# Edge attention: scores three groups ahead, the next lap's scores turned amid the sums, each slot summed before a bank is cleared

## The edit

On VectorE, group 3 is weighed straight after it is scored, the scans of the turned scores come ahead of both halves of the next-but-one lap's first multiplication, and that lap's first scoring comes behind the maxima. On TensorE the next lap's scores are turned ahead of the sums of group 2, the end values are spread between its halves, and the turning of the maxima and the product of the drops stand ahead of the sums of group 3. ScalarE takes the drop's exponential ahead of the first move of group 3 and the others between its first and second move. Each slot sums first, then waits for the move and clears the next bank; `bring_down` waits for the last clear of the lap before in place of its sum.

```diff
--- before.py
+++ after.py
@@ -955,10 +955,12 @@
                 act.wait_ge(first_far, lap + 1)
                 act.activation(node_hot[:], node_hot[:], ACT.Relu, bias=1.0, scale=-1.0).then_inc(first_marked, 1)
 
+            def drop_factor(i, par):
+                act.wait_ge(dropped, 2 * i + par + 1)
+                act.activation(drop[:, 1:2], drop[:, 0:1], ACT.Exp).then_inc(drop_exp, 1)
+
             def exps(i, par):
                 lap = 2 * i + par
-                act.wait_ge(dropped, lap + 1)
-                act.activation(drop[:, 1:2], drop[:, 0:1], ACT.Exp).then_inc(drop_exp, 1)
                 act.wait_ge(below_made, lap + 1)
                 act.activation(shown_exps, below[:].rearrange("p h s -> p s h"), ACT.Exp).then_inc(exps_shown, 1)
                 act.activation(kv[:, par].rearrange("p g j w -> p (g j) w")[:, :, 2 * F:2 * F + HEADS],
@@ -969,9 +971,13 @@
                     stage_lap(*following(i, par, 2))
                 for g in range(RING):
                     after = RING * (left + 1) - 1 - g
+                    if left and g == RING - 1:
+                        drop_factor(*following(i, par, 1))
                     move_out(i, par, g, 0)
                     if after >= 7:
                         measure_hot(*ahead(i, par, g, 7))
+                    if left and g == RING - 1:
+                        exps(*following(i, par, 1))
                     move_out(i, par, g, 1)
                     if after >= 7:
                         mark_hot(*ahead(i, par, g, 7))
@@ -981,8 +987,6 @@
                     if after >= 1:
                         copy_turned(*ahead(i, par, g, 1))
                     move_out(i, par, g, 3)
-                if left:
-                    exps(*following(i, par, 1))
 
             stage_lap(0, 0)
             stage_lap(0, 1)
@@ -992,6 +996,7 @@
             copy_turned(0, 0, 0)
             mark_first(0, 0)
             act.wait_ge(cleared, 2)
+            drop_factor(0, 0)
             exps(0, 0)
             act.wait_ge(banks_cleared, 1)
             edge_laps(act, turn)
@@ -1093,7 +1098,7 @@
 
                 lap = 2 * i + par
                 bank = dve.snap(lap_reg, min_val=0, max_val=BANKS - 1)
-                wait(dve, summed, LAP * lap)
+                dve.wait_ge(banks_cleared, LAP * lap + 1)
                 dve.wait_ge(rescale_d, RESCALE_STEPS * lap + 2)
                 sums = ps_sum[:, bass.ds(bank * BANK, F)].rearrange("p (h d) -> p h d", d=DH)
                 dve.tensor_tensor(sums, sums, rescale[:].unsqueeze(2).to_broadcast([P, HEADS, DH]),
@@ -1111,35 +1116,33 @@
                 bring_down(i, par)
                 for g in range(1, RING):
 
-                    far = left > 1 or (left and g < last)
                     if left:
                         score_group(*nxt, g)
-                    if g == last:
-                        weigh_group(i, par, g)
-                    if far:
+                    if left and g < last:
                         multiply_half(*ahead(i, par, g, RING + 1), 0)
-                    if left and g == last:
-                        own_ends(*nxt)
-                    if far:
                         multiply_half(*ahead(i, par, g, RING + 1), 1)
-                    if g < last:
-                        weigh_group(i, par, g)
+                    weigh_group(i, par, g)
                 if left:
+                    own_ends(*nxt)
                     spread_own(*nxt)
                 if left > 1:
-                    score_group(*following(i, par, 2), 0)
+                    multiply_half(*following(i, par, 2), 0, 0)
                 if left:
                     candidates(*nxt)
                     ends_max(*nxt)
                     maxima(*nxt)
                 if left > 1:
-                    multiply_half(*following(i, par, 2), 1, 0)
+                    multiply_half(*following(i, par, 2), 0, 1)
                 if left:
                     drop_rows(*nxt)
                     keep_last(*nxt)
+                if left > 1:
+                    score_group(*following(i, par, 2), 0)
+                if left:
                     take_rescale(*nxt)
                     take_maxima(*nxt)
                 if left > 1:
+                    multiply_half(*following(i, par, 2), 1, 0)
                     multiply_half(*following(i, par, 2), 1, 1)
 
             dve.memset(kv[:, :, :, :, RW - 1:RW], 1.0).then_inc(cleared, 1)
@@ -1215,10 +1218,11 @@
                     own = pe.snap(own_regs[j], min_val=0, max_val=BANKS - 1)
                     after = pe.snap(next_regs[j], min_val=0, max_val=BANKS - 1)
 
-                    wait(pe, moved_out, GS * n + j - 1)
-                    clear_bank(after)
                     pe.matmul(ps_sum[:, bass.ds(own * BANK, AW)], hot_m[:, g % 2, j, :], kv[:, par, g, j, F:RW],
                               start=False, stop=True, skip_group_check=True).then_inc(summed, 1)
+
+                    wait(pe, moved_out, GS * n + j - 1)
+                    clear_bank(after).then_inc(banks_cleared, 1)
 
             def sum_group(i, par, g):
                 sum_half(i, par, g, 0)
@@ -1247,33 +1251,35 @@
 
             def turn(i, par, left):
                 nxt = following(i, par, 1)
-                for g in range(RING - 1):
+                last = RING - 1
+                for g in range(last):
                     after = RING * (left + 1) - 1 - g
                     if g > 0:
                         steer(i, par, g)
                     if g > 0 and after >= PICK_AHEAD:
                         pick_half(*ahead(i, par, g, PICK_AHEAD), 0)
                         pick_half(*ahead(i, par, g, PICK_AHEAD), 1)
+                    if left and g == last - 1:
+                        turn_score(*nxt)
                     sum_half(i, par, g, 0)
+                    if left and g == last - 1:
+                        spread_ends(*nxt)
                     turn_hot(*ahead(i, par, g, 1))
                     sum_half(i, par, g, 1)
-                last = RING - 1
                 steer(i, par, last)
-                if left:
-                    turn_score(*nxt)
                 if left > 1:
                     pick_half(*ahead(i, par, last, PICK_AHEAD), 0)
+                if left:
+                    turn_m(*nxt)
+                    drop_nodes(*nxt)
                 sum_half(i, par, last, 0)
                 if left:
-                    spread_ends(*nxt)
                     turn_hot(*ahead(i, par, last, 1))
-                sum_half(i, par, last, 1)
                 if left > 1:
                     pick_half(*ahead(i, par, last, PICK_AHEAD), 1)
+                sum_half(i, par, last, 1)
                 if left:
-                    turn_m(*nxt)
                     steer(*nxt, 0)
-                    drop_nodes(*nxt)
                 if left > 1:
                     pick_half(*following(i, par, 2), 2, 0)
                     pick_half(*following(i, par, 2), 2, 1)
```

## The computation

```python
q = (feat @ Wq).reshape(N, H, D)
k = (feat_c @ Wk).reshape(N, H, D)
v = (feat_c @ Wv).reshape(N, H, D)
e = jnp.einsum('ehd,ehd->eh', k[edge_src], q[edge_dst]) / np.sqrt(H * D)
m = jax.ops.segment_max(e, edge_dst, num_segments=N)
p = jnp.exp(e - m[edge_dst])
z = jax.ops.segment_sum(p, edge_dst, num_segments=N)
a = p / z[edge_dst]
msg = v[edge_src] * a[:, :, None]
ft2 = jax.ops.segment_sum(msg, edge_dst, num_segments=N)
```

## The kernel as it stood

| | |
|---|---|
| time, median of 3 (lowest to highest) | 2918.4 us (2914.51 to 2920.42) |
| the profiled execution, time / span | 2918.75 us / 2917.1 us |
| TensorE matmul busy | 2160.6 us (74%) |
| VectorE busy | 1790.4 us (61%) |
| ScalarE busy | 1391.2 us (48%) |
| GpSimd busy | 1637.2 us (56%) |
| TensorE clock granted, mean of the span / from 300 to 1300 us | 0.892 / 1.00 |
| 500 to 700 us (attention), busy of 200 us: TensorE, VectorE, ScalarE, GpSimd | 172.55, 159.33, 122.72, 138.91 us |

### Profiler output for the unedited kernel

One profiled execution on the slowest core, in us unless ns is written; L12 is line 12 of the kernel. 1 busy time (PEld: TensorE's weight loads), 2 busy tenths in 40 slices (PEclk: granted clock), 3 DMA queues, 4 the chain that ended last, 5 costly groups with the idle time before them and its releaser, 6 DMA issues. The chain is left out here.

```text
span 2917.1 us, 52699 instructions
## 1 busy us (share of the span) xinstructions
PE 2160.6 (74%) x10266; PEld 1523.6 (52%) x10267; DVE 1790.4 (61%) x3813; ACT 1391.2 (48%) x3656; POOL 1637.2 (56%) x1742
## 2 busy tenths in 40 slices
PE   8937888888888888886999994555555555555555
PEld 5525555555555555554888882334344343333444
DVE  5547778777878788785899994333333333333347
ACT  2224666666656666664554443444444444444333
POOL 0027676766766666672111116777777777777730
PEclk9958999999999999998999997777777777777789
DMA  4427777777777777774111103333333333333321
GB/s 149 141 87 225 216 222 219 221 218 221 221 216 221 217 215 221 218 220 115 33 36 32 36 27 90 105 105 105 106 104 105 106 104 105 105 105 106 104 71 70
DMA packets 157139, 404.29 MB, mean 139 GB/s; under 512 B 37109, under 2 KB 59086, under 8 KB 157102
## 3 DMA queue, kind: packets, MB, share of 16 engines
q0 software_dynamic: 108800, 334.60, 39.0%
q1 hardware_dynamic: 48302, 69.25, 7.3%
HBM read 376.28 MB, written 27.42 MB: 138 GB/s over the span
## 5 line engine op out<-in xcount | busy, mean ns | idle before, releaser
L891 POOL DMA_INDIRECT kv<-kv_rows,stage x832 | 786.5, 945 | 370.3 <-issue 246.5
L1400 PE MATMUL ps_mean<-r_buf,hot 128*128 128x256 f32 x1664 | 597.2, 522 | 462.4 <-DMA r_buf<-x_rows,stage 446.3
L1330 POOL DMA_INDIRECT r_buf<-x_rows,stage x832 | 786.2, 945 | 258.1 <-issue 224.4
L1384 DVE TENSOR_TENSOR nodes<-nodes,ps_mean 128x256 f32 x832 | 350.3, 421 | 683.8 <-PE ps_mean L1400 636.7
L1400 PEld LDWEIGHTS ps_mean<-r_buf,hot 128*128 128x128 f32 x1664 | 409.8, 258 | 649.7 <-issue 372.9
L1351 ACT ACTIVATE hot<-iota_f,neg_loc 128x128 f32<-128x128 f32 x832 | 265.6, 389 | 530.1 <-PE ps_mean L1400 530.1
L1220 PE MATMUL ps_sum<-kv,hot_m 128*128 128x265 f32 x1664 | 510.7, 401 | 0.0
L944 ACT ACTIVATE nodes<-ps_sum x832 | 327.7, 394 | 324.5 <-PE ps_sum L1220 239.3
L1201 PE MATMUL ps_q<-nodes,hot_t 128*128 x2496 | 376.9, 283 | 65.6 <-DVE kv L1009 33.8
L1009 DVE TENSOR_TENSOR kv<-kv,ps_q 128x512 f32<-128x512 f32 x416 | 273.6, 678 | 148.8 <-DMA kv<-kv_rows,stage 147.3
L1201 PEld LDWEIGHTS ps_q<-nodes,hot_t 128*128 128x128 bf16 x2496 | 242.0, 97 | 215.4 <-issue 127.4
(11 more groups left out here) (193 smaller groups left out, 2331.2 us busy)
## 6 DMA issues: line engine op xcount, KB each, us to landing
loc_all<-loc_rows SPq DMA_DIRECT2D x52, 512.0 KB
kv<-kv_rows,stage POOLq DMA_INDIRECT x832, 3.6
r_buf<-x_rows,stage POOLq DMA_INDIRECT x832, 2.7
kv_rows<-kv_sb SPq DMA_DIRECT2D x10, 1280.0 KB, 5.7
cut_in<-cut_rows SPq DMA_DIRECT2D x416, 8.1 KB
xt<-in_xT SPq DMA_DIRECT2D x10, 640.0 KB, 6.8
x_all<-in_x SPq DMA_DIRECT2D x24, 256.0 KB, 2.6
x_rows<-x_all POOLq DMA_DIRECT2D x24, 256.0 KB, 2.5
```

What stands on the lines that cost most here:

```text
L891: pool.indirect_dma_start(out=kv[:, par, g, j, 0:2 * F], out_offset=None, in_=e.kv_rows[:, :], in_offset=bass.IndirectOffsetOnAxis(ap=e.st ...
L1330: pool.indirect_dma_start(out=r_buf[:, g, j, :], out_offset=None, in_=e.x1_rows[:, :], in_offset=bass.IndirectOffsetOnAxis(ap=e.stage[:, 0 ...
L1384: dve.tensor_tensor(dst, dst, ps_sum[:, g % 2, j, 0:F], ALU.add).then_inc(added, 1)
L1400: pe.matmul(ps_sum[:, g % 2, j, 0:F], hot[:, g % 2, j, :], r_buf[:, g, j, :], start=True, stop=True).then_inc(summed, 1)
```

## Measured

New time over old: 1.0397, so slower.

The kernel after takes 3031.45 us (median of 4 runs, 3027.29 to 3040.18), the kernel before beside it 2916.45 us: ratio 1.0397, 95% interval 1.0370 to 1.0423. It is 115 us slower, where 36 us less was forecast.

A forecast was written before the change was run, and what follows sets the result against it. The prediction took each attention lap as a ring that would become TensorE's own work, 20.5 to 21.0 us in place of 21.66; 0.7 us (0.4 to 1.1) over 52 laps is 36 us, 2918.4 - 36 = 2882 us, range 2850 to 2914.

The forecast's parts named there:

- 36 us less was forecast: Edge attention: 0.7 us (0.4 to 1.1) saved a lap over 52 laps, 2918.4 to 2882 us; chance of faster 0.78.
- The path becomes TensorE's own work, 20.5 to 21.0 us a lap.: Attention lap: 21.66 us less waits gives 19.9; two register loads at about 0.3 us each and jitter come back.
- The two waits that I took away: TensorE's idle times in the lap read: 0.71 us at the drop product and 0.80 us at the clear.
- VectorE's scans start near 1039.5 us: Scores turned ahead of group 2's sums let the scans start 2.8 us sooner, inside VectorE's wait for the gather.
- not about 2.7: Sums of group 3, now behind the drop product, taken as about 2.7 us from the sums of group 2.
- the one lap read, 21.66 us: TensorE's lap from first clear to next, 1029.30 to 1050.96, from which the forecast subtracted the waits.
- GpSimd's queue allows no lap under about 20 us.: GpSimd's queue of gathers is near behind: its waits for sums, 94.3 us in about 46 laps, are 2 us a lap.
- The strongest way to the other side: the gather ahead of the candidates is late.: Late gather or exponentials hold the drop product and group 3's sums: 0.4 us more a lap, 2939 us; slower 0.13.
- Summing before clearing saves 0.1 to 0.3 us a lap.: At the lap's head, the sum put ahead of the clear saves perhaps 0.1 to 0.3 us.
- The new order shortens the way from the scores to the exponentials.: Edge attention: the scores below the maxima were estimated to come about 2.5 us sooner, ahead of the rescaling.

## Afterwards

### Why the prediction was wrong

**The main cause of the loss is where the 512 KB load of the lap falls among the gathers.** In the kernel before it is issued while GpSimd's gathers pause; cutting it to 4 KB there saves 4 us (2909.17 to 2905.17 us). The new order moves the pause, the load now runs among the gathers on which VectorE waits next, and cutting it to 4 KB saves 90 us (3031.45 to 2941.1 us). (The cut leaves out the local numbers of the later laps.) Issuing it two groups later, which moved the eight small loads beside it too, brings the changed kernel to 2909.29 us, the time of the kernel before (ratio 1.0008). So of 4.0% lost, the ratios 1.0397 and 1.0100 after, and 1.0 and 0.9982 before, put 2.8% on this collision: 3.0% that the bytes cost in the changed kernel, less the 0.2% that they cost before.

The mechanism, as the records show it: while the load moves at 175 to 217 KB a us, the gathers fall from 206 to 55 and 125 KB a us. The last gather of group 3 is complete 5.8 us after its issue in place of 4.0, and 3.9 us with the load cut to 4 KB. The Trainium skill, "DMA: Bandwidth & Descriptors", section "Queues, rings and completion order", says that each DMA engine takes turns between the queues that it has work for, packet by packet. The trace agrees in so far as the gathers are slowed by the load and not stopped; in the us in which the load moved 217 KB and the gathers 55, the split was far from even, and no run here tells why.

**Why a late landing costs lap time: a ring that the change closed.** TensorE's turning of the scores waits until VectorE has weighed group 3, and it now stands ahead of the sums of group 2. These free the buffers of the next gathers of group 2, with group 3's behind them in GpSimd's order; group 3's gather feeds the score for which the turning waits one lap later. In one lap of the changed kernel these links follow each other without a gap: sums end, 0.8 us to the first gather, eight gathers to 1017.17 us, landing to 1021.89, 4.7 us on VectorE, turning, sums, 23.1 us from turning to turning. It is so in all 42 laps between 300 and 1300 us: in the mean 4.4 us from the turning to the first gather of group 2, 8.9 us to the issue of group 3's last, 6.0 us to VectorE's multiplication and 4.8 us to the next turning add up to the lap of 24.1 us, and GpSimd, VectorE and TensorE each wait at their link in every lap. With the load cut to 4 KB the third link is 4.0 us, the first 4.7, the other two as before, and the lap 22.5 us. Moving the turning behind the first half of the sums took 42 us off (3031.45 to 2989.4 us; 37 us by the ratios), the direction that the ring gives at about half of the 1.4 us a lap that left it.

Point by point:

- *The path becomes TensorE's own work, 20.5 to 21.0 us a lap.* This is the step that failed: the lap measured 24.1 us, set by the ring above. The two waits that I took away did go (33.2 to 1.0 us at the drop product, 41.1 to 0.7 us at the first sum, in 1000 us), but TensorE idles 85.1 us ahead of the turning instead, 2 us in every lap. I had VectorE's scans start near 1039.5 us, 2.8 us sooner than before, because VectorE had finished its work on group 3 by then in the trace of before; I treated that as given, where it hangs on gathers that the change itself delays. Two readings were a little off besides, without weight for the outcome: the sums of group 2 took 2.9 us in those rows (1039.03 to 1041.92), not about 2.7, and the one lap read, 21.66 us, is shorter than the mean of 21.86.
- *GpSimd's queue allows no lap under about 20 us.* True as a rate, and no argument for the time. What counted was when a gather may start and when it lands. I looked at how much GpSimd waits and not at what ran in its pause: SyncE's load isn't in any wait of the kernel before, since it was hidden.
- *The strongest way to the other side: the gather ahead of the candidates is late.* Not there. The multiplications amid the scans don't wait for it; the waits for gathers are at those of groups 2 and 3, 1.3 and 3.5 us a lap. Nor does the drop product wait (1.0 us in 1000). The time did come out on the slower side, but not by this way.
- *Summing before clearing saves 0.1 to 0.3 us a lap.* Right in kind, a little more in size: alone it brings the kernel before from 2907.84 to 2888.85 us, 0.37 us a lap.
- *The new order shortens the way from the scores to the exponentials.* It did: VectorE's wait at the rescaling fell from 0.77 us a lap to 0.01. It bought nothing, since another path sets the lap.

Open: with the bytes gone the changed kernel still takes 1.0% more than before, with load and small loads moved it takes the same (ratio 1.0008). The granted clock is 0.96 in the changed kernel with or without the bytes, 0.98 with the load moved, 1.00 before, and the traces show where that falls on the ring: from the turning to the first gather of group 2 are 3.9 us at the full clock and 5.5 us where it has fallen to 1.2 GHz, in 14 of 42 laps of the changed kernel, 22 of 44 with the load cut to 4 KB and 10 of 46 with it moved. That is an estimated 0.5, 0.8 and 0.3 us a lap, and could be all of the 0.6 us that is left without the bytes; no run took it away. What the small loads (8.1 KB each, eight a lap) cost was not tried. How much of the gain of the slot's order is still in the changed kernel isn't known either. Putting back half of the change (TensorE's and ScalarE's order) gave 3097.02 us, since VectorE's new order and TensorE's old one wait for each other, and turning early without ScalarE's new order gave 3054.09 us.

### What to carry to other kernels

Before an order is changed, look at what runs in the pauses that it fills or moves: a bulk load that costs 4 us in a pause of the gathers cost 90 us among them. Where a buffer is freed by work that stands behind a wait for data from the same ring of buffers, follow that ring once round with its landing time, and not only the engines' busy sums. And when an order of two coupled engines changes, the halves can't be judged one by one; take away a cost (bytes) and leave the order in place.

### What the runs showed of the hardware that was not expected

A load of 512 KB from SyncE's queue drew out a gather that GpSimd issued at the same time: it was complete 5.8 us after its issue, against 3.9 us with the load cut to 4 KB, although the DMA engines' mean busy share was 0.66 over that stretch of 1000 us; afterwards the gathers made up for it at 308 KB a us, against their usual 210. The mean share said nothing of the collision. TensorE's granted clock fell from 1.00 to 0.96 in the mean: it stood at 1.2 GHz for 85 of 1000 us, each time after TensorE had stood idle for 1.9 to 3.3 us, and not after every such idle time. In the ring such a stretch cost about 1.6 us (5.5 against 3.9 us from the turning to the first gather).
